# Dense stage of a graph network kernel: another order of work over steps and halves, and running counts summed on TensorE

### Which function is being tuned?

```python
def gnn(node, src, dst, edge):                      # L0: two layers
    node = mlp(node, ne...); e = mlp(edge, ee...)   # mlp: relu(x @ w1 + b1) @ w2 + b2
    for l in range(2):
        s, d = node[src], node[dst]
        fwd = mlp(concat(s, e, d), ml[l]...)
        bwd = mlp(concat(d, e, s), ml[l]...)
        node = mlp(node.at[dst].add(fwd).at[src].add(bwd), agg...)
    return node

h = relu(layernorm(x)); x = x + gnn(h, src, dst, edge)
h = relu(layernorm(x)); x = x + h + segment_sum(h[src], dst)
```

### What was edited?

The four edge and node tiles of a step are handled in two halves, each with its own PSUM hand-over, and each engine's program interleaves stages of up to four steps: TensorE runs the next step's transposes, half 0 of this step, the next hidden layers, half 1, and the next step's sum of marks. The bias is one matmul of 512 columns for a half, instead of two of 256. VectorE no longer updates the running counts four times a step. It makes eight bf16 marks, TensorE sums them in PSUM, and VectorE adds the sums once a step; what earlier tiles of the same step add to a rank comes from `corr`, made in setup. GpSimd scatters in halves, destinations and sources of two tiles each. In the norm stage a partition holds four neighbouring rows instead of rows 128 apart.

```diff
-            nc.scalar.activation(g["ebias"][:, :], fps[:, 3, 0:256], ACT.Copy)
+            nc.scalar.activation(g["ebias"][:, 0:256], fps[:, 3, 0:256], ACT.Copy)
+            nc.scalar.activation(g["ebias"][:, 256:512], fps[:, 3, 0:256], ACT.Copy)
...
+            step(v.memset(g["corr"][:, :, :], 0.0))
+            for j, blk in enumerate(("blk_d", "blk_s")):
+                for t in range(1, 4):
+                    for before in range(t):
+                        step(v.tensor_tensor(same[:, :], g[blk][:, before:EC:4], g[blk][:, t:EC:4], ALU.is_equal))
+                        step(v.tensor_tensor(g["corr"][:, :, 4 * j + t], g["corr"][:, :, 4 * j + t], same[:, :], ALU.add))
...
-        ret = q.sb("ret", [P, 512])
+        ret = q.sb("ret", [P, 2, 512])
...
+        mark = [q.sb(f"mark{s}", [P, 8, NS], BF16) for s in range(2)]
...
-        ab_ps = q.ps("ab_ps", [P, 2, 2, 256])
-        e_ps = q.ps("e_ps", [P, 2, 2, 256])
+        ab_ps = q.ps("ab_ps", [P, 512])
+        e_ps = q.ps("e_ps", [P, 512])
+        run_ps = q.ps("run_ps", [P, 2, 512])
...
+        def stage(do, m, at):
+
+            turn, s = m + at // 2, at % 2
+            if isinstance(turn, int) and not 0 <= turn < turns_n:
+                return
+            do(turn, s)
+
+        def turns(eng, body, split=None):
+            body(0)
+            if split:
+                with eng.Fori(1, split) as m:
+                    body(m)
+            with eng.Fori(split or 1, turns_n - 2) as m:
+                body(m)
+            body(turns_n - 2)
+            body(turns_n - 1)
...
+            def body(m, whole):
+                for s in range(2):
+                    stage(load_x, m, s + 3)
+                    stage(lambda turn, slot: load_ea(turn, slot, whole), m, s + 2)
+                    stage(store, m, s - 1)
...
+            def rectify_edges(m, s):
+                i = m * 2 + s
                 act.wait_ge(re_m, i + 1)
-                if positive(i * 2):
-                    act.wait_ge(e_m, i * 2)
-                nc.scalar.activation(ret[:, :], re_ps[:, :], ACT.Relu, bias=g["ee_b1"][:, 0:1]).then_inc(re_c, 1)
-                for k in range(2):
+                if positive(i * 2 - 2):
+                    act.wait_ge(e_m, i * 2 - 2)
+                nc.scalar.activation(ret[:, s, :], re_ps[:, :], ACT.Relu, bias=g["ee_b1"][:, 0:1]).then_inc(re_c, 1)
+
+            def half(k):
+                def do(m, s):
+                    i = m * 2 + s
                     act.wait_ge(ab_m, i * 2 + k + 1)
-                    nc.scalar.activation(t_sb[s][:, 2 * k:2 * k + 2, 0:256], ab_ps[:, k, :, :], ACT.Copy).then_inc(ab_c, 1)
-                if after:
-                    normalise(*after)
-
-                if positive(m * 64):
-                    act.wait_ge(sd_out[s], m * 64)
-                    act.wait_ge(ss_out[s], m * 64)
-                act.wait_ge(e_m, i * 2 + 2)
-                for rec, done in ((rec_d[s], e_c), (rec_s[s], recs_done)):
+                    nc.scalar.activation(t_sb[s][:, 2 * k:2 * k + 2, 0:256], ab_ps[:, :].rearrange("p (t f) -> p t f", t=2),
+                                         ACT.Copy).then_inc(ab_c, 1)
+                    if k == 0 and positive(m * 64):
+                        act.wait_ge(sd_out[s], m * 64)
+                        act.wait_ge(ss_out[s], m * 64)
+                    act.wait_ge(e_m, i * 2 + k + 1)
+                    e_v = e_ps[:, :].rearrange("p (t f) -> p t f", t=2)
                     for at, c in ((0, 0), (E1AT, 128)):
-                        nc.scalar.activation(rec[:, :, at:at + 128], e_ps[:, :, :, c:c + 128].rearrange("p k h f -> p (k h) f"),
-                                             ACT.Copy).then_inc(done, 1)
-
+                        nc.scalar.activation(rec_d[s][:, 2 * k:2 * k + 2, at:at + 128], e_v[:, :, c:c + 128], ACT.Copy)
+                    for at, c in ((0, 0), (E1AT, 128)):
+                        last = nc.scalar.activation(rec_s[s][:, 2 * k:2 * k + 2, at:at + 128], e_v[:, :, c:c + 128], ACT.Copy)
+                    last.then_inc(e_c, 1)
+                return do
+
+            def body(m):
+                for s in range(2):
+                    stage(copy_ht, m, s + 1)
+                    stage(copy_eat, m, s + 1)
+                    stage(half(0), m, s)
+                    stage(rectify_nodes, m, s + 1)
+                    stage(rectify_edges, m, s + 1)
+                    stage(half(1), m, s)
+                    stage(normalise, m, s + 2)
+                    stage(root, m, s + 3)
+
+            root(0, 0)
+            normalise(0, 0)
+            copy_ht(0, 0)
+            copy_eat(0, 0)
+            rectify_nodes(0, 0)
+            rectify_edges(0, 0)
+            root(0, 1)
+            normalise(0, 1)
+            root(1, 0)
             turns(act, body)
...
+            def half(k):
+                def do(m, s):
+                    i = m * 2 + s
+                    pe.wait_ge(r1_c, i + 1)
+                    if positive(i * 2 + k):
+                        pe.wait_ge(ab_c, i * 2 + k)
                     for hh in range(2):
-                        last = nc.tensor.matmul(ab_ps[:, k, hh, :], t_sb[s][:, 2 * k + hh, 256:384],
+                        last = nc.tensor.matmul(ab_ps[:, hh * 256:hh * 256 + 256], t_sb[s][:, 2 * k + hh, 256:384],
                                                 g["f0"][:, 0:256], start=True, stop=True)
                     last.then_inc(ab_m, 1)
-                pe.wait_ge(re_c, i + 1)
-                if positive(i * 2):
-                    pe.wait_ge(recs_done, i * 2)
-                for k in range(2):
+                    pe.wait_ge(re_c, i + 1)
+                    if positive(i * 2 + k):
+                        pe.wait_ge(e_c, i * 2 + k)
+                    nc.tensor.matmul(e_ps[:, :], g["onesrow"][0:1, :], g["ebias"][0:1, :], start=True, stop=False)
                     for hh in range(2):
                         t = 2 * k + hh
-                        nc.tensor.matmul(e_ps[:, k, hh, :], g["onesrow"][0:1, :], g["ebias"][0:1, :], start=True, stop=False)
-                        last = nc.tensor.matmul(e_ps[:, k, hh, :], ret[:, t * P:t * P + P], g["fe"][:, :],
-                                                start=False, stop=True)
+                        last = nc.tensor.matmul(e_ps[:, hh * 256:hh * 256 + 256], ret[:, s, t * P:t * P + P], g["fe"][:, :],
+                                                start=False, stop=hh == 1)
                     last.then_inc(e_m, 1)
-
+                return do
+
+            def sum_marks(m, s):
+                i = m * 2 + s
+                pe.wait_ge(marked, i * 8 + 8)
+                if positive(i):
+                    pe.wait_ge(run_done, i * 2)
+                for j in range(2):
+                    for t in range(4):
+                        last = nc.tensor.matmul(run_ps[:, j, 0:NS], g["identb"][:, :], mark[s][:, 4 * j + t, :], start=t == 0, stop=t == 3)
+                last.then_inc(marks_summed, 1)
+
+            def body(m):
+                for s in range(2):
+                    stage(turn_nodes, m, s + 1)
+                    stage(turn_edges, m, s + 1)
+                    stage(half(0), m, s)
+                    stage(node_hidden, m, s + 1)
+                    stage(edge_hidden, m, s + 1)
+                    stage(half(1), m, s)
+                    stage(sum_marks, m, s + 1)
+
+            turn_nodes(0, 0)
+            turn_edges(0, 0)
+            node_hidden(0, 0)
+            edge_hidden(0, 0)
+            sum_marks(0, 0)
             turns(pe, body)
...
+            def find(m, s):
+                i = m * 2 + s
+                if positive(i - 1):
+                    dve.wait_ge(marks_summed, i - 1)
+                for j, (name, _) in enumerate(lists):
+                    for t in range(4):
+                        v.tensor_scalar(mark[s][:, 4 * j + t, :], g["iotah"][:, :], g["blk_" + name][:, bass.ds(i * 4 + t, 1)], None,
+                                        ALU.is_equal).then_inc(marked, 1)
+                if positive(i):
+                    dve.wait_ge(marks_summed, i)
+                    for j, (_, run) in enumerate(lists):
+                        v.tensor_tensor(g[run][:, :], g[run][:, :], run_ps[:, j, 0:NS], ALU.add).then_inc(run_done, 1)
+                    dve.wait_ge(run_done, i * 2)
                 if positive(i):
                     dve.wait_ge(pos_done, i)
-                for t in range(4):
-                    if t == 2 and after:
-                        scale(*after)
-                    for j, (run, blk) in enumerate((("run_d", "blk_d"), ("run_s", "blk_s"))):
-                        if positive(i * 16 + t * 4 + j - 1):
-                            dve.wait_ge(rank, i * 16 + t * 4 + j - 1)
-                        v.scalar_tensor_tensor(junk[:, j, :], g["iota0"][:, :], g[blk][:, bass.ds(i * 4 + t, 1)], g[run][:, :],
```

(168 more changed lines are left out.)

71 lines of the change are left out of this document (17 added, 54 removed).

### What did one profiled run look like?

The page is one execution under the profiler, slowest core; times in us unless marked ns, Lnnn a source line. Parts: engine busy times, 40 slices in busy tenths (PEclk is TensorE's granted clock), DMA queues, the critical chain, the costliest instruction groups (busy, mean ns, idle before and its releaser), DMA issues. The chain is left out here.

```text
span 5925.2 us, 145760 instructions
## 1 busy us (share of the span) xinstructions
PE 4637.1 (78%) x27401; PEld 3513.3 (59%) x27402; DVE 3621.2 (61%) x11379; ACT 2216.1 (37%) x6147; POOL 3469.0 (59%) x3449
## 2 busy tenths in 40 slices
PE   8449999999999799999999888888888400476766
PEld 2124444444444688888888788888888300355555
DVE  8836666666667466666666566665555688433333
ACT  0024444444444355555555444444444444100000
POOL 0015555555555677777777677777777200466665
PEclk9756666666666899999999999999999755555666
DMA  9954444444444688887777677876666798655555
GB/s 388 429 196 139 139 141 138 141 140 137 139 145 139 180 230 230 228 234 234 230 232 233 184 182 182 185 180 182 181 184 180 193 252 250 161 133 136 132 136 132
DMA packets 1270498, 1127.06 MB, mean 190 GB/s; under 512 B 201532, under 2 KB 1194534, under 8 KB 1262120
## 3 DMA queue, kind: packets, MB, share of 16 engines
q1 hardware_dynamic: 958440, 757.25, 41.4%
q0 software_dynamic: 122112, 277.60, 18.6%
q10 hardware_dynamic: 189904, 91.77, 5.6%
HBM read 581.29 MB, written 545.84 MB: 190 GB/s over the span
## 5 line engine op out<-in xcount | busy, mean ns | idle before, releaser
L868 POOL DMA_INDIRECT l_nbr<-t,l_rec x2080 | 2018.8, 971 | 669.5 <-issue 574.9
L712 POOL DMA_INDIRECT he<-rec_d,pos x392 | 462.8, 1181 | 918.6 <-ACT rec_d L597 814.1
L1252 POOL DMA_INDIRECT sp_nbr<-h_tab,sp_meta x560 | 528.7, 944 | 736.8 <-DMA sp_meta<-he 586.7
L1313 PE MATMUL sp_ps<-sp_xh,ident 128*128 x1120 | 392.6, 450 | 678.6 <-DMA sp_nbr<-h_tab,sp_meta 559.3
L890 DVE TENSOR_TENSOR l_nbr<-l_nbr,l_rec 128x256 f32<-128x256 f32 x1040 | 437.6, 421 | 530.3 <-DMA l_nbr<-t,l_rec 528.8
L954 PE MATMUL l_s_ps<-l_oh,l_msg 128*128 128x128 f32 x4160 | 654.4, 280 | 99.0 <-ACT l_msg L1010 96.9
L1313 PEld LDWEIGHTS sp_ps<-sp_xh,ident 128*128 128x128 f32 x1120 | 262.8, 291 | 788.8 <-issue 787.2
L944 PE MATMUL l_pre_ps<-l_own,l_oht 128*128 128x128 f32 x4160 | 695.9, 290 | 4.2 <-DMA l_own<-t 4.2
L1010 ACT ACTIVATE l_msg<-l_pre 128x256 f32<-128x256 f32 x1040 | 434.3, 418 | 566.9 <-DVE l_pre L899 548.0
L899 DVE TENSOR_TENSOR l_pre<-l_pre_ps,l_nbr 128x256 f32<-128x256 f32 x1040 | 437.2, 420 | 342.0 <-PE l_pre_ps L944 331.5
L954 PEld LDWEIGHTS l_s_ps<-l_oh,l_msg 128*128 128x128 f32 x4160 | 551.2, 193 | 126.4 <-ACT l_msg L1010 123.0
(11 more groups left out here) (246 smaller groups left out, 9325.2 us busy)
## 6 DMA issues: line engine op xcount, KB each, us to landing
l_rec<-he SPq DMA_DIRECT2D x520, 264.0 KB
he<-wide SPq DMA_DIRECT2D x65, 2080.0 KB, 48.0
l_own<-t SPq DMA_DIRECT2D x1040, 128.0 KB
t<-l_res SPq DMA_DIRECT2D x520, 192.0 KB
t<-t_sb SPq DMA_DIRECT2D x98, 768.0 KB, 4.0
sp_xh<-xh_tab SPq DMA_DIRECT2D x71, 512.0 KB, 4.7
out<-sp_acc ACTq DMA_DIRECT2D x544, 64.0 KB
l_nbr<-t,l_rec POOLq DMA_INDIRECT x2080
```

What stands on the lines that cost most here:

```text
L712: pool.indirect_dma_start(he[:, :], bass.IndirectOffsetOnAxis(ap=pos[s][:, t:t + 1], axis=0), rec_d[s][:, t, :], None).then_inc(sd_out[s], 16)
L868: pool.indirect_dma_start(nbr[:, c, :], None, t_in[0:NP, :].rearrange("r (a f) -> (r a) f", f=P), bass.IndirectOffsetOnAxis(ap=rec[:, c, m ...
L1252: pool.indirect_dma_start(nbr[:, j, :], None, h_tab[:, :], bass.IndirectOffsetOnAxis(ap=meta[:, j, 3:4].bitcast(I32), axis=0)).then_inc(nb ...
L1313: nc.tensor.matmul(bank(j), g["ident"][:, :], xh[:, bass.ds(slot, 1), :].rearrange("p a f -> p (a f)"), start=True, stop=False)
```

### How fast was the old version?

| | |
|---|---|
| time, median of 3 | 5908.61 us (5903.42 to 5918.01) |
| profiled execution | 5926.95 us, span 5925.2 us, mean granted clock 0.798 |
| busy over the span | PE 4637.1 us (78%), PEld 3513.3 (59%), DVE 3621.2 (61%), ACT 2216.1 (37%), POOL 3469.0 (59%) |
| dense stage | from about 375 to about 1,990 us of the span |
| dense, 600 to 1,900 us | DVE busy 887.71 us, ACT 584.00, POOL 756.49, DMA engines 43% |
| norm, 4,750 to 4,900 us | DVE busy 133.57 us, ACT 66.70, PE 0, DMA engines 90% |
| 300 to 340 us | only DMA works (the clearing of `he`), DMA engines 101% |

### What was predicted before the run?

The prediction took TensorE at a low clock to bound the dense stage; a clock of about 0.85 would cut 98 steps from 16.1 to 15.0 us, 108 us less, giving 5,800 us, between 5,630 and 6,060.

### Faster or slower?

New time over old: 0.9868, so faster.

The changed kernel takes 5835.48 us (median of 4 runs, 5826.04 to 5836.54) against 5911.98 us for the kernel before: a ratio of 0.9868, 95% interval 0.9851 to 0.9885, 76 us less.

A forecast was written before the change was run, and what follows sets the result against it.

The forecast's parts named there:

- TensorE at a low clock sets the step.: Dense stage: TensorE, busy 14.8 us of each 16.1 us step at a granted clock of 0.66, sets the period.
- The clock rises to 0.85, since one-row bias matmuls get spread between full ones.: Dense stage, TensorE: spreading the one-row bias matmuls lifts the clock from 0.66 to about 0.85, giving a 15.0 us step.
- a cost of 1.9 us a step placed in a gap: Dense stage, TensorE: eight added bf16 matmuls of 392 columns, 0.23 us each, add 1.9 us a step within a gap.
- A new gap of 3.8 us, four copies and the normalisation before the next transposes.: Dense stage, TensorE: next transposes wait for four half-size record copies and the normalisation, 3.8 us with 0.4 of hand-over.
- The forecast's sum: Dense step period: 14.8 x 0.66 / clock - 0.4 + 3.8, so 13.2 us at full clock, 14.9 at 0.85.
- The forecast of 15.0 us: Dense stage: a step expected to take 15.0 us instead of 16.1, 108 us less over 98 steps.
- The clock stays and the step costs 18.2 us: Rival, dense stage: clock stays 0.66 as gap and marks leave the mix thin; kernel 6,110 us; chance of slower 0.35.
- Setup and norm count as nothing.: Setup corrections hide behind clearing the record table; VectorE, 89% busy, bounds the norm stage; both counted as nothing.

### Why the forecast came out right, and which of its steps did not

**The main cause.** The change adds eight bf16 matmuls a step, 128 rows high, with which TensorE sums the marks that say which block each edge end belongs to. With them TensorE's granted clock in the dense stage rose, and that made the kernel faster. Before, TensorE was busy for 92% of the time at a clock of 0.66. With the ranking put back on VectorE in the changed kernel it took 5920.59 us at 0.73, the time of before; with the eight matmuls added again and their results unused, 5823.22 us at 0.87. All of these 97 us lie in the second half of the stage, where from 1,400 to 1,800 us a step takes 12.0 us instead of 14.4, at a clock of 1.00 instead of 0.81 (the kernel before: 16.1 us). In the first half, from 900 to 1,300 us, it takes 17.3 us with and without them. The kernel got only 76 us faster, because the new order of SyncE's program puts the store of `t`, the products of each node, behind loads: ScalarE waited for its landing for 338.0 us in 93 waits, all but 42 us of it in the first half. With the store issued first and nothing else touched the kernel took 5528.93 us. Whether it is the height of the added matmuls that counts, or their type or only that they fill time, was not varied.

**"TensorE at a low clock sets the step."** Right. A one-line edit of the kernel before that makes the bias matmul 128 rows high instead of one, with the same columns, gave a clock of 0.81 and 5620.14 us. The Trainium skill ("TensorE: Matmul & The Clock Gate", Part 1: The HAM clock gate) says that the throttled state is the default and that activity releases it. The traces agree in that the clock is 0.50 where TensorE does nothing (310 to 330 us), but busy time alone does not order these kernels: from 600 to 1,500 us TensorE was busy for 829.53 of 900 us before (92%) and for 754.07 (84%) with the high bias matmul, and the lower share had the higher clock.

**"The clock rises to 0.85, since one-row bias matmuls get spread between full ones."** The number was near (0.90 from 600 to 1,800 us), the reason was not borne out; this is the step that failed. In the order of before, TensorE's order by halves alone, which spreads them, left the clock at 0.64, and the kernel took 6051.39 us. The changed kernel without its mark matmuls had 0.73 from 600 to 1,500 us, and 0.81 at 14.4 us a step in the second half, where the store holds nobody up; so some other part of the pipeline helps there, and which one was not tried. Making the one-row matmuls high raised the clock, and so did the added mark matmuls, which the forecast had entered only as a cost of 1.9 us a step placed in a gap. In the order of before the marks alone gave 0.94 and 5606.49 us.

**"A new gap of 3.8 us, four copies and the normalisation before the next transposes."** The mechanism was right and the size a little too large: with the store first, the mark matmuls begin at 1009.87 and the transposes at 1012.85, 3.0 us, of which TensorE is idle for 1.5. The forecast's sum gave 13.2 us a step at full clock; that kernel has 11.9. Of the difference 0.8 us is the gap. Most of the rest is TensorE's other work, which the sum puts at 9.4 us and the trace at about 9.0 (788.49 of 900 us busy, or 10.4 us a step, less 1.5 for the marks).

**A wait the forecast did not have.** It followed ScalarE, TensorE, VectorE and GpSimd and never SyncE's queue. In the step read, the store waited 5.5 us for its turn (data ready at 1007.48, issue at 1012.98). It landed after 9.2 us in the median of the stretch where a one-partition edge load is issued right ahead of it, against 4.3 us where that load has 15 partitions. So the dense stage ran at 17.7 us a step in its first half and at 12.0 in its second. The forecast of 15.0 us against a measured mean of (1849.4 - 405.0) / 97 = 14.9 is thus luck, two errors that cancel: a missing wait, and a step too long without it. That the one-partition load itself slows the landing is read from the two halves of a trace, and was not tried by itself. The halves differ in the same way without the marks (8.7 and 4.2 us) and, less, with the store issued first (5.7 and 3.6 us); the kernel before has such loads too, but behind the store, and its store lands in 4.0 us throughout. The Trainium skill ("DMA: Bandwidth & Descriptors", Issuing engines are not separate DMA queues) says that DMAs started by the scalar, sync or gpsimd engine run on the same 16 DMA engines and interleave. No run here tells such contention from the cost of the load itself; the run with the store first shows only that the order of issue, on the same queue, decided the wait.

**"The clock stays and the step costs 18.2 us", the way to the other side.** It did not come, but the first half of the stage, at 17.7 us, was near it in time for another reason, at a clock of 0.87 from 900 to 1,300 us. Without the marks the pipeline as it stands would have been worth nothing (ratio 1.0003): what it gains in the second half it loses to the wait in the first.

**"Setup and norm count as nothing."** The dense stage began at the same time, 367.9 and 367.8 us. The norm stage took 5.7 us more with four neighbouring rows a partition, although its DMA engines fell from 90% busy (4,750 to 4,900 us of the kernel before) to 78% (4,650 to 4,800 us of the changed one): VectorE is busy for 89% and 88% there. These few us, and 5.4 in the flow stages, are why 100 us in the dense stage became 92 between the two profiled executions. The medians differ by 76, as the profiled execution of the kernel before was 15 us above its median.

**The chances.** The forecast gave 0.60 to a faster kernel and 0.05 to an unchanged one. Its own 5,800 us is 1.8% below the kernel before, and the measured time 1.3% below: with a sum that small, more of the chance belonged near no change.

### What carries over to other kernels?

Read the granted clock next to the busy share. Where TensorE is busy all the time at a low clock, look for matmuls that use few rows, try them at full height if that costs no columns (here 5.2% of the kernel), and price added work on TensorE by what it does to the clock and not only by its length. Expect nothing from a higher clock in a stretch that something else holds: in the first half of the stage it rose from 0.73 to 0.83 and the step stayed at 17.3 us. Where one engine issues both, put the store whose buffer is needed soonest ahead of loads that wait for something later. And split a stage in two before trusting its mean: here 14.9 us a step was 17.7 and then 12.0.

### What did the hardware show that was not expected?

- Matmuls whose results nobody reads made the kernel 97 us faster (5920.59 to 5823.22 us), with the clock going from 0.73 to 0.87, and left the first half of the dense stage as it was.
- The bias matmul with 128 rows instead of one, at equal columns, gave a clock of 0.81 instead of 0.66, and a kernel 5.2% faster (interval of the ratio 0.9436 to 0.9529).
- GpSimd's scatters of `rec_d` were shorter in the changed kernel, 996 ns instead of 1185 in the mean. VectorE was busy for 59% instead of 68% in that stretch, but its busy share is not the reason: with the store first it was busy for 77% (694.29 of 900 us), and they took 1027 ns. Which of its instructions matter was not tried.
- The issue of the edge load of one partition took 1.8 us in the median of 54 in the changed kernel and 3.3 us in the kernel before, that of 15 partitions 0.35 us in the median of 44.
